# Window attention: score products in the 64x64 quarters of TensorE's array

## The diff under test

Queries are kept plain (`q`, 112 partitions x 8 windows x 49). Each window and image has a score product of its own, 48 rows x 49 columns: the image chooses the half of the array's rows and the bank, the window's place in its duo chooses the half of the columns, so that window 0 of a duo lands on partitions 0 to 48 and window 1 on 64 to 112. A duo's four products take two of the three banks in turn; signals and waits are per duo, no longer per window, and before each duo's products TensorE waits until the duo before has been read by VectorE. Scores, maxima and bias tables get 113 partitions, of which 49 to 63 are unused; the transposes take 113 rows in and give 98 rows of 113 columns out, and ScalarE's copy picks the two times 49 out of each 128. ScalarE evicts the queries in one instruction of 112 partitions, not two of 48.

```diff
-        qbd = [sb(f"qbd{a}", [PP, NWC, 2 * N]) for a in range(2)]
+        q = [sb(f"q{a}", [PP, NWC, N]) for a in range(2)]
-        s_sb = [sb(f"s{i}", [2 * N, 2, HN]) for i in range(2)]
+        s_sb = [sb(f"s{i}", [QP, 2, HN]) for i in range(2)]
...
+            def score_bank(d, img):
+                return ps_s[(2 * d + img) % 3]
             def scores(n, d, a):
                 if d == 0:
-                    pe.wait_ge(q_set, n * 2 + 2)
-                pe.wait_ge(kex_set, n * NWC + 2 * d + 2)
-                for win in (2 * d, 2 * d + 1):
-                    if win >= 3:
-                        pe.wait_ge(s_biased, n * NWC + win - 2)
-                    elif at_edges(n)[1]:
-                        pe.wait_ge(s_biased, n * NWC + (-1, 0, -2)[win])
-                    pe.matmul(ps_s[win % 3][0:2 * N, 0:HN], qbd[a][:, win, :],
-                              kex[a][:, win, :, :].rearrange("c h k -> c (h k)"), start=True, stop=True).then_inc(s_mm, 1)
+                    pe.wait_ge(q_set, n + 1)
+                pe.wait_ge(kex_set, n * DUOS + d + 1)
+                if not isinstance(n, int) or n * DUOS + d >= 1:
+                    pe.wait_ge(s_biased, n * DUOS + d)
+                pe.nop(nofuse=True)
+                for u in range(2):
+                    for img in range(2):
+                        win, group = 2 * d + u, slice(BO * img, BO * img + C)
+                        mm = pe.matmul(score_bank(d, img)[BO * u:BO * u + N, 0:HN], q[a][group, win, :],
+                                       kex[a][group, win, :, :].rearrange("c h k -> c (h k)"), start=True, stop=True)
+                mm.then_inc(s_mm, 1)
...
-                        mm = pe.transpose(ps_t[0:2 * N, i, part], s_sb[d % 2][:, i, part], w("ident"))
+                        mm = pe.transpose(ps_t[0:2 * N, i, j * 2 * BO:j * 2 * BO + QP], s_sb[d % 2][:, i, part], w("ident"))
...
-                                           pt[win // 2][:, win % 2, j, img, :], vs[a][:, block, :], start=True, stop=True)
+                                           pt[win // 2][:, img, j, win % 2, :], vs[a][:, block, :], start=True, stop=True)
...
-                for i in range(2):
-                    rows = slice(BO * i, BO * i + C)
-                    act.activation(qbd[a][rows, :, i * N:(i + 1) * N], ps_m[1][rows, 0:T2].rearrange("c (w k) -> c w k", w=NWC),
-                                   ACT.Identity, bias=bqs[rows, :]).then_inc(q_set, 1)
+                act.activation(q[a][:, :, :], ps_m[1][0:PP, 0:T2].rearrange("c (w k) -> c w k", w=NWC),
+                               ACT.Identity, bias=bqs[:, :]).then_inc(q_set, 1)
...
-                act.activation(pt[d][:, :, :, :, :].rearrange("q w j i n -> q w (j i n)"), ps_t[0:2 * N, :, 0:HN],
+                act.activation(pt[d][:, :, :, :, :].rearrange("q i j u n -> q i (j u) n"),
+                               ps_t[0:2 * N, :, 0:HEADS * BO].rearrange("q i (g n) -> q i g n", n=BO)[:, :, :, 0:N],
                                ACT.Copy).then_inc(pt_set, 1)
...
-                    dve.wait_ge(s_mm, n * NWC + win + 1)
+                    if k == 0:
+                        dve.wait_ge(s_mm, t + 1)
...
-                    dve.tensor_tensor(s_sb[i][:, k, :], ps_s[win % 3][0:2 * N, 0:HN],
-                                      bias[:, low, int(win == NWC - 1), :], ALU.add).then_inc(s_biased, 1)
+                    ins = dve.tensor_tensor(s_sb[i][:, k, :], ps_s[(2 * d + k) % 3][0:QP, 0:HN],
+                                      bias[:, low, int(d == DUOS - 1), :], ALU.add)
+                ins.then_inc(s_biased, 1)
```

More of the change, by code:

```diff
@@ L93 @@
     "g1": (PP, 1), "be1": (PP, 1), "bq": (PP, 1), "bk": (PP, 1), "bv": (PP, 1), "bp": (PP, 1),
-    "g2": (PP, 1), "be2": (PP, 1), "rel": (2 * N, HN), "masked": (2 * N, 4 * N),
+    "g2": (PP, 1), "be2": (PP, 1), "rel": (QP, HN), "masked": (QP, 4 * N),
     "center": (PP, PP), "sum": (PP, PP), "head": (PP, HEADS), "eps": (PP, 1),
-    "couple": (2 * N, 2), "own": (2 * N, 2 * HD), "ident": (2 * N, 2 * N), "pick": (QP, 2 * N),
+    "couple": (2 * N, 2), "own": (2 * N, 2 * HD), "ident": (QP, QP), "pick": (QP, 2 * N),
 })
@@ L422, in attention @@
         bqs, bks, bvs, bps = sb("bqs", [PP, 1]), sb("bks", [PP, 1]), sb("bvs", [PP, 1]), sb("bps", [PP, 1])
-        bias = sb("bias", [2 * N, 2, 2, HN])
+        bias = sb("bias", [QP, 2, 2, HN])
         xin = [sb(f"xin{a}", [PP, WS, XP]) for a in range(2)]
@@ L434, in attention @@
         ks = sb("ks", [PP, NWC, N])
-        qbd = [sb(f"qbd{a}", [PP, NWC, 2 * N]) for a in range(2)]
+        q = [sb(f"q{a}", [PP, NWC, N]) for a in range(2)]
         kex = [sb(f"kex{a}", [PP, NWC, HEADS, N]) for a in range(2)]
         vs = [sb(f"vs{a}", [2 * N, NWC * 2 * (HEADS // 2), VW]) for a in range(2)]
-        s_sb = [sb(f"s{i}", [2 * N, 2, HN]) for i in range(2)]
-        mx = [sb(f"mx{i}", [2 * N, 2, HEADS]) for i in range(2)]
+        s_sb = [sb(f"s{i}", [QP, 2, HN]) for i in range(2)]
+        mx = [sb(f"mx{i}", [QP, 2, HEADS]) for i in range(2)]
         pt = [sb(f"pt{d}", [2 * N, 2, HEADS // 2, 2, N]) for d in range(DUOS)]
@@ L508, in by_head @@
         def by_head(tile):
-            return tile[:, :, :].rearrange("q w (h k) -> q (w h) k", h=HEADS)
+            return tile[:, :, :].rearrange("q i (h k) -> q (i h) k", h=HEADS)
         def windows(ap):
@@ L573, in _ @@
             for a in range(2):
-                pool.memset(qbd[a][:, :, :], 0.0)
                 pool.memset(xres[a][:, :, :], 0.0)
@@ L604, in shift @@
                 pool.tensor_tensor(by_head(s_sb[1]), by_head(s_sb[1]),
-                                   mx[1][:, :, :].rearrange("q w h -> q (w h)").unsqueeze(2).to_broadcast([2 * N, 2 * HEADS, N]),
+                                   mx[1][:, :, :].rearrange("q i h -> q (i h)").unsqueeze(2).to_broadcast([QP, 2 * HEADS, N]),
                                    ALU.subtract).then_inc(pool_shifted, 1)
@@ L611, in keys @@
                 if at_edges(n)[0]:
-                    pool.wait_ge(s_mm, n * NWC - NWC)
+                    pool.wait_ge(s_mm, n * DUOS - DUOS)
                 for win in range(NWC):
-                    pool.tensor_tensor(kex[a][:, win, :, :],
-                                       ks[:, win, :].unsqueeze(1).to_broadcast([PP, HEADS, N]),
-                                       w("head").unsqueeze(2).to_broadcast([PP, HEADS, N]), ALU.mult).then_inc(kex_set, 1)
+                    ins = pool.tensor_tensor(kex[a][:, win, :, :],
+                                             ks[:, win, :].unsqueeze(1).to_broadcast([PP, HEADS, N]),
+                                             w("head").unsqueeze(2).to_broadcast([PP, HEADS, N]), ALU.mult)
+                    if win % 2 == 1:
+                        ins.then_inc(kex_set, 1)
             def normalize2(n, m, a):
@@ L855, in queries @@
                 if at_edges(n)[0]:
-                    act.wait_ge(s_mm, n * NWC - NWC)
-                for i in range(2):
-                    rows = slice(BO * i, BO * i + C)
-                    act.activation(qbd[a][rows, :, i * N:(i + 1) * N], ps_m[1][rows, 0:T2].rearrange("c (w k) -> c w k", w=NWC),
-                                   ACT.Identity, bias=bqs[rows, :]).then_inc(q_set, 1)
+                    act.wait_ge(s_mm, n * DUOS - DUOS)
+                act.activation(q[a][:, :, :], ps_m[1][0:PP, 0:T2].rearrange("c (w k) -> c w k", w=NWC),
+                               ACT.Identity, bias=bqs[:, :]).then_inc(q_set, 1)
             def keys(n):
@@ L864, in keys @@
                 if at_edges(n)[1]:
-                    act.wait_ge(kex_set, n * NWC)
+                    act.wait_ge(kex_set, n * DUOS)
                 act.activation(ks[:, :, :], ps_m[0][0:PP, 0:T2].rearrange("c (w k) -> c w k", w=NWC),
@@ L980, in _ @@
         def _(dve):
+            for i in range(3):
+                dve.memset(ps_s[i][BO // 2:BO, :], 0.0)
             dve.memset(ps_o[BO // 2:BO, :], 1.0).then_inc(o_rows_set, 1)
@@ L991, in _ @@
                                   w("rel").rearrange("q (h k) -> q h k", h=HEADS),
-                                  masked[:, s, :].unsqueeze(1).to_broadcast([2 * N, HEADS, N]), ALU.add).then_inc(tables, 1)
+                                  masked[:, s, :].unsqueeze(1).to_broadcast([QP, HEADS, N]), ALU.add).then_inc(tables, 1)
             dve.wait_ge(bias_mm, 1)
@@ L1008, in add_tables @@
                 for k in range(2):
-                    win = 2 * d + k
-                    dve.wait_ge(s_mm, n * NWC + win + 1)
+                    if k == 0:
+                        dve.wait_ge(s_mm, t + 1)
                     if k == 0 and (not isinstance(n, int) or t >= 2):
                         dve.wait_ge(t_mm, t - 1)
-                    dve.tensor_tensor(s_sb[i][:, k, :], ps_s[win % 3][0:2 * N, 0:HN],
-                                      bias[:, low, int(win == NWC - 1), :], ALU.add).then_inc(s_biased, 1)
```

(19 more changed lines are left out.)

## The computation

```python
xw = window_partition(roll(layer_norm(x)), 7).reshape(-1, N, C)   # N = 49, C = 48
qkv = (xw @ w_qkv + b_qkv).reshape(-1, N, 3, 6, 8).transpose(2, 0, 3, 1, 4)
q, k, v = qkv[0] * SCALE, qkv[1], qkv[2]
attn = einsum('whnd,whmd->whnm', q, k) + rel_bias                 # 6 heads
attn = softmax(attn + shift_mask)
o = einsum('whnm,whmd->whnd', attn, v).reshape(-1, N, C) @ w_proj + b_proj
```

## Where the time went without the edit

| | before |
|---|---|
| time, median of 3 runs | 3708.64 us (3707.18 to 3715.95) |
| the profiled execution | 3707.4 us, span 3705.6 us |
| busy share: PE, PEld, DVE, ACT, POOL | 93%, 65%, 77%, 64%, 55% |
| granted TensorE clock, mean | 0.972 |
| 1500 to 2000 us: PE, DVE, ACT, POOL busy | 473.50, 392.13, 378.14, 334.99 us of 500 |
| granted clock in that stretch | 1.00 |

### Profiler output for the unedited kernel

One profiled execution on the slowest core, in us unless ns is written; L12 is line 12 of the kernel. 1 busy time (PEld: TensorE's weight loads), 2 busy tenths in 40 slices (PEclk: granted clock), 3 DMA queues, 4 the chain that ended last, 5 costly groups with the idle time before them and its releaser, 6 DMA issues. The chain is left out here.

```text
span 3705.6 us, 94419 instructions
## 1 busy us (share of the span) xinstructions
PE 3445.4 (93%) x31796; PEld 2390.5 (65%) x31796; DVE 2853.4 (77%) x4885; ACT 2389.6 (64%) x4324; POOL 2047.7 (55%) x2188
## 2 busy tenths in 40 slices
PE   6898879999999999999999999999599999999998
PEld 3566557667667667667667667666366666666665
DVE  4543457777777777777777777777599999999998
ACT  3432337777777777777777777777366666666665
POOL 1110146666666666666666666666255555555554
PEclk8898789999999999999999999999799999999999
DMA  4331021111111111111111111111566665666663
GB/s 113 105 103 44 22 61 40 38 35 39 38 34 39 38 35 39 38 34 39 38 34 39 38 34 39 38 34 37 82 109 113 109 108 99 105 105 112 111 104 62
DMA packets 235789, 230.18 MB, mean 62 GB/s; under 512 B 118064, under 2 KB 230704, under 8 KB 232624
## 3 DMA queue, kind: packets, MB, share of 16 engines
q1 hardware_dynamic: 235696, 229.14, 30.6%
HBM read 151.26 MB, written 77.76 MB: 62 GB/s over the span
## 5 line engine op out<-in xcount | busy, mean ns | idle before, releaser
L614 POOL TENSOR_TENSOR kex<-ks,cw 112x294 f32<-112x294 f32 x1024 | 734.2, 750 | 232.8 <-ACT ks L866 232.8
L674 PE MATMUL ps_s<-kex,qbd 112*98 112x294 f32 x2048 | 592.4, 411 | 0.0
L1256 POOL TENSOR_TENSOR ya_lo<-ya,ya_hi 128x464 fp32r<-128x464 f32 x224 | 284.4, 1270 | 310.1 <-DVE ya_hi L1426 210.4
L1013 DVE TENSOR_TENSOR s<-ps_s,bias 98x294 f32<-98x294 f32 x1024 | 434.9, 454 | 14.1 <-PE ps_s L674 2.2
L674 PEld LDWEIGHTS ps_s<-kex,qbd 112*98 112x98 f32 x2048 | 318.4, 165 | 165.3 <-issue 80.2
L889 ACT ACTIVATE pt<-ps_t 98x588 f32<-98x588 f32 x512 | 338.1, 660 | 120.2 <-PE ps_t L685 114.5
L1025 DVE TENSOR_REDUCE mx<-s 98x12 f32<-98x588 f32 x512 | 390.8, 763 | 13.2
L1262 POOL TENSOR_TENSOR hid_a_lo<-hid_a,hid_a_hi 128x448 fp32r<-128x448 f32 x224 | 298.1, 1331 | 183.9 <-ACT hid_a_hi L1353 183.9
L1029 DVE TENSOR_TENSOR s<-s,mx 98x588 f32<-98x588 f32 x384 | 388.5, 1012 | 13.1
L685 PEld LDWEIGHTS ps_t<-cw,s 98*98 98x98 f32 x3072 | 300.6, 127 | 101.8 <-issue 46.9
L882 ACT ACTIVATE s<-s 98x588 f32<-98x588 f32 x512 | 354.4, 692 | 4.5 <-DVE s L1029 1.4
(11 more groups left out here) (164 smaller groups left out, 7186.2 us busy)
## 6 DMA issues: line engine op xcount, KB each, us to landing
ya<-y_chunks SPq DMA_DIRECT2D x64, 532.9 KB, 6.4
y_chunks<-y SPq DMA_DIRECT2D x256, 76.1 KB, 1.8
xin<-x_chunks SPq DMA_DIRECT2D x256, 73.5 KB, 2.5
xres<-x_chunks SPq DMA_DIRECT2D x256, 73.5 KB, 1.9
x_chunks<-xo SPq DMA_DIRECT2D x256, 73.5 KB, 1.8
out<-xr SPq DMA_DIRECT2D x32, 588.0 KB, 5.4
yb<-y_chunks SPq DMA_DIRECT2D x96, 177.6 KB, 8.1
xr<-x_chunks SPq DMA_DIRECT2D x32, 514.5 KB, 5.7
```

Source lines behind the costliest of these rows:

```text
L614: pool.tensor_tensor(kex[a][:, win, :, :], ks[:, win, :].unsqueeze(1).to_broadcast([PP, HEADS, N]), w("head").unsqueeze(2).to_broadcast([P ...
L674: pe.matmul(ps_s[win % 3][0:2 * N, 0:HN], qbd[a][:, win, :], kex[a][:, win, :, :].rearrange("c h k -> c (h k)"), start=True, stop=True).th ...
L1013: dve.tensor_tensor(s_sb[i][:, k, :], ps_s[win % 3][0:2 * N, 0:HN], bias[:, low, int(win == NWC - 1), :], ALU.add).then_inc(s_biased, 1)
```

## Timing with the edit

Change in run time: -1.0%.

The kernel after the change takes 3673.02 us (median of 4 runs, 3667.27 to 3677.14) where the kernel before takes 3709.57: ratio 0.9898, 95% interval 0.9877 to 0.9918, so 36.5 us faster. The profiled execution has a span of 3665.5 us against 3705.6.

A forecast was written before the change was run, and what follows sets the result against it. TensorE was taken to pace the 128 attention chunks, with chains over ScalarE, GpSimd and VectorE limiting the gain: of 1.6 us net a chunk (205 us), 0.7 us was kept, 90 us in all, giving 3620 us, range 3540 to 3725.

The forecast's parts named there:

- all four quarters run at once: Score products on TensorE: column halves overlap per the trace, row halves assumed to; eight instructions then need two slots, about 0.5 us.
- The price: TensorE per chunk: four duos save 1.96 us, longer transposes cost 0.3 to 0.4 us, net 1.6 us.
- The longer transposes: Transposes on TensorE stream 113 columns instead of 98: at most 0.1 us a duo, 0.3 to 0.4 us a chunk.
- what was kept of the saving: Attention chunk: first duo's 0.4 us whole, 0.2 of second, 0.1 of third, little of fourth: 0.7 us, 90 us in all.
- chains that keep their length: Work over ScalarE, GpSimd and VectorE behind the second, third and fourth duos was claimed to stay as long as before.
- the mechanism that was named: Second duo's saving runs into the variance product's wait for GpSimd's split; behind the third, TensorE already waits 0.72 us.
- The fourth duo, written off: Behind the fourth duo TensorE sometimes waits 0.20 us for GpSimd's copy of `h`; little of its saving kept.
- The slower outcome: Row halves do not overlap, four products take 0.99 us, transposes add 38 us: 3746 us; chance of slower 0.16.

## Review

### Why the prediction was right in direction and wrong in size

The main cause of the measured outcome: the scores of a duo (two windows) take TensorE 0.64 us instead of 0.99, but the kernel got only 36.5 us faster, because three of a chunk's four duos lie where TensorE is tied to a chain over ScalarE, GpSimd and VectorE, which makes the layer norm's output `h`. That part reaches from the centre product over the query product to the first products with the value weights, and fell only from 10.58 to 10.38 us a chunk. The first duo alone lies in the rest, which TensorE runs without a wait, and that fell from 5.76 to 5.57 us. Inside the chain's part the stretch from the centre to the query product, with the second and third duo, even grew from 7.35 to 7.50 us. Two tests show the chain: with a third duo's products left out of the kernel after altogether that stretch stayed at 7.5 us, and with GpSimd's splits of the squares left out of both kernels, which shortens the chain, the change was worth 70.0 us.

- That all four quarters run at once was forecast without a row for the halves of the rows, and holds: four matmuls start together.
- The price was mis-sized. A duo was put at 0.5 us and takes 0.64 to 0.65, and the products beside it take up to 0.1 us longer to the next start (0.75 for 0.67 before a duo, 0.76 for 0.66 behind one). The longer transposes were put at 0.3 to 0.4 us a chunk; they take 0.58 us where six took 0.52, four times, so 0.24, and putting the old ones back shortened a step by 0.14 us. TensorE's busy time fell by 0.64 us a chunk, not by 1.6.
- The step that failed is what was kept of the saving: 0.7 us a chunk, as 0.4 of the first duo, 0.2 of the second, 0.1 of the third and little of the fourth, with chains that keep their length. The first brought 0.20: 0.35 less what the transposes and the product ahead of it take longer. The second and third together brought -0.15, as their stretch grew: the chain did not keep its length but ended 0.16 us later behind the centre product (7.20 to 7.36 us to the end of `h`). Its first link, the centre product, stands behind quarter products and takes 0.1 us longer, ScalarE's squares end 0.16 us later, and `h` on VectorE takes 0.71 us instead of 0.61, as it overlaps GpSimd's subtraction of the maxima for longer. That TensorE's saving turned into waits there, about 0.2 us for the split squares and 0.28 us more before the queries, is the mechanism that was named; that the change would lengthen the chain was put at nothing.
- The fourth duo, written off behind GpSimd's copy of `h`, brought 0.35 us: the copy ends 0.27 us sooner behind the query product. The query product now waits for `h`, while the second logarithm, which the copy follows by 3.2 us in both kernels, ended 0.13 us sooner behind the centre product. This was not foreseen, so the sum, 0.20 - 0.15 + 0.35 = 0.40 us a chunk, lies nearer to the forecast than its terms do, by luck.
- The price alone would not have mended the forecast: with one of two window products left out of the kernel before, at the 0.5 us a duo of the forecast and with the old transposes, the steps at full clock (24 of 102) were 0.46 us shorter, no more.
- Not foreseen: the start of the stage. The first three chunks took 8.5 us longer, with TensorE's granted clock at 0.71 on average where it was 0.91; why was not tried. The steady gain of 49 us less this is the 40 us between the profiled spans.
- The slower outcome, by row halves that do not overlap, is ruled out by the counts: four matmuls in flight at once.
- Not separated by a run: ScalarE evicts the queries in one instruction instead of two. Before the change the second ended 2.21 us behind the query product and GpSimd's copy of `h`, which the same products with the value weights wait for, at 3.04 or later, so it did not hold them.

### What to carry to other kernels

Before pricing a saving on the busiest engine, cut its loop into stretches between the points where it waits, and keep in full only what lies in a stretch without a wait at its end: here that was one of four equal savings, and the share of busy time (95% in this stage) said nothing of that. For the other stretches ask whether the change makes the chain itself longer, by links on the busiest engine or by work that now overlaps on two others. A product in quarters of the array costs more than its two slots: count the changeover on both sides, and what the new layout does to its readers, as the transposes here. And test a saving by leaving the work out only with the granted clock beside it: a kernel with work left out can be slower than the whole one.

### What the runs showed of the hardware

- Less work made TensorE slower. In the kernel after, with a 1.00 us wait before the queries, the granted clock is 1.00 from 545 to 2400 us. With the third duo left out, TensorE waited 0.54 and then 1.03 us in the same stretch, and the clock then fell to 0.50 for 12.5 us; the kernel lost 206.8 us. With half the products left out of the kernel before, waits of 0.25, 0.41 and 1.03 us were followed by such a fall in most chunks, 78 of 102, and the kernel lost 46.8 us to the kernel before, which has twice the score products.
- Eight quarter instructions of 294 columns take 0.64 us to the next start, where the four full-array instructions that they replace took 0.99: not half, but 0.65 of it.
- Weights for a product in quarters were not loaded ahead: their load begins with the duo, at 1508.02, and so does the first product, where the full-array weights of before were loaded 0.33 us ahead.
- VectorE's `h` got longer by the time for which GpSimd's subtraction of the maxima ran beside it: 0.57 us with no overlap (without the splits), 0.61 with 0.18 us (before), 0.71 with 0.29 (after), 0.78 with 0.36 (after, with the old transposes), 1.07 with 0.65 (before, with half the score products). In the last four its time less the overlap is 0.42 us each. No run changed the overlap alone.
